# A transformer layer with routed experts on one core: shared accumulators, maxima turned at once, work moved between GpSimd, VectorE, ScalarE and TensorE

### What is the reference?

```python
x = x + attention(layernorm(x))            # 16 heads of 8, causal, q and k normalised per head, then rope
x = x + experts(layernorm(x))
# attention, per head:
q, k = rope(layernorm(q) * gamma + beta), rope(layernorm(k) * gamma + beta)
attn = softmax(where(mask, q @ k.T / sqrt(8), -inf)); out = attn @ v; return concat(out) @ Wo.T + bo
# experts, per row: 4 groups of 4 experts; keep the 2 best groups, then the 2 best experts
scores = softmax(x @ gate_w.T); picked = top2(kept(scores + gate_b))
h = silu(x @ We1 + be1) * (x @ We3 + be3)  # 16 experts of width 64
y = sum over picked of scores[e] * (h[e] @ We2[e] + be2[e])
z = (silu(x @ ws1 + bs1) * (x @ ws3 + bs3)) @ ws2 + bs2   # shared experts, width 128
return y + z
```

### Which lines change?

- The value columns of a head are followed or led by nine columns of zeros, so that two groups of heads sum into one accumulator (18 rows per head in place of 9). It is copied out, turned and normalised once for two units; the rows of Wo are permuted to match.
- The maxima of a unit are laid out so that one transpose turns all 32 columns, in place of four of 8 columns.
- The inverse roots of the layer norms, but for the first and the last, go from VectorE to GpSimd; so does the addition of one to tanh from ScalarE, for chunks 0 to 2. The bf16 middle part goes from VectorE to ScalarE. GpSimd's scalar operations have two operators each.
- The group choice of the router compares all groups with each other, in fewer steps.
- For chunk 3 the experts use the function Silu (`moe_s`), then `moe_m` multiplies by the other factor; the gate's weights are split in three bf16 parts and spread over the partitions by matmuls (`comb3`, `cT3`, `wide`), without DRAM.
- ORDER is new throughout.

```diff
-WEIGHT_OF = ("moe_h", "moe_h", "moe_h", "moe_h_dve")
+LAST = NX - 1
+SPLIT = 3
+NORM_ON_DVE = (("norm", 0), ("norm2", NX - 1))
...
-moe_h_dve.3.6 moe_a.3.7 moe_y.3.3 moe_a.3.8 moe_g.3.7 moe_y.3.4 moe_y.3.5 moe_g.3.8 moe_h_dve.3.7 moe_y.3.6
-moe_h_dve.3.8 moe_y.3.7 moe_y.3.8 y_leave.3 yturn.3@5 final.3 store.3
...
+moeG.3.8@4 moe_s.3.7 wide.3.3@5 moe_h_dve.3.3 wide.3.4@2 moe_h_dve.3.4 moe_y.3.0 moe_y.3.1 moe_y.3.2 wide.3.5@5
+moe_h_dve.3.5 wide.3.6@1 moe_h_dve.3.6 moe_y.3.3 store.2 moe_y.3.4 moeL.3.7@5 moeL.3.8@1 moe_s.3.8 moe_m.3.7 moe_m.3.8
+moe_y.3.5 wide.3.7@5 wide.3.8@1 moe_h_dve.3.7 moe_h_dve.3.8 moe_y.3.6 moe_y.3.7 moe_y.3.8 y_leave.3 yturn.3@3 final.3
+store.3
 """
...
-        v_ones = sb("v_ones", [P, B, KT, H, VC])
-        mx_full = sb("mx_full", [P, 2, TPC, 2, 2])
-        mx_diag = sb("mx_diag", [P, 2, TPC, 2, 2])
-        negmax = sb("negmax", [P, TPC, 2, 2, 2], BF16)
-        maxT = sb("maxT", [8, 2, CH], BF16)
+        v_ones = sb("v_ones", [P, B, KT, H + 1, 2, VC])
+        mx_full = sb("mx_full", [P, 2, 2, 2, TPC])
+        mx_diag = sb("mx_diag", [P, 2, 2, 2, TPC])
+        negmax = sb("negmax", [P, 2, 2, 2, TPC], BF16)
+        maxT = sb("maxT", [8 * TPC, 2, P], BF16)
...
-                wb = w.bitcast(BF16)
-                for qt in range(TPC):
-                    src = negmax[:, qt, :, :, :].rearrange("p a r m -> p (a r m)")
-                    last = pe.transpose(wb[0:8, qt * P:(qt + 1) * P], src, ident_bf[:, :])
-                last.then_inc(work_full, 1)
+                src = negmax[:, :, :, :, :].rearrange("p a r m t -> p (a r m t)")
+                pe.transpose(w.bitcast(BF16)[0:8 * TPC, 0:P], src, ident_bf[:, :]).then_inc(work_full, 1)
...
-                if k == 0 and a >= 1:
-                    pe.wait_ge(o_ready, a)
+                if k == 0 and a >= 2 and g % 2 == 0:
+                    pe.wait_ge(o_ready, a // 2)
                 todo = [(kt, 2 * m + par, BANKS[s, i], col, cols, q0) for i, pieces in enumerate(bursts_of(c)[k])
                         for m, kt, col, cols, q0 in pieces for par in range(2)]
                 for kt, j, n, col, cols, q0 in sorted(todo):
-                    last = pe.matmul(acc[32 * j:32 * j + VC, q0:q0 + cols], v_ones[:, b, kt, G * g + j, :],
-                                     probs[:, n % P_RING, j % 2, col:col + cols], start=(kt == 0),
-                                     stop=(k == len(bursts_of(c)) - 1), tile_position=(0, 32 * j),
+                    at = 2 * VC * (G * g + j) + VC * (1 - g % 2)
+                    own_then_zeros = v_ones[:, b, kt, :, :, :].rearrange("p h z v -> p (h z v)")[:, at:at + 2 * VC]
+                    last = pe.matmul(acc[32 * j:32 * j + 2 * VC, q0:q0 + cols], own_then_zeros,
+                                     probs[:, n % P_RING, j % 2, col:col + cols], start=(kt == 0 and g % 2 == 0),
+                                     stop=(k == len(bursts_of(c)) - 1 and g % 2 == 1), tile_position=(0, 32 * j),
                                      skip_group_check=True)
...
+            def combine_parts_turn(x):
+                w = fill("cT3", x).bitcast(BF16)
+                pe.wait_ge(comb3_ready, 1)
+                for t in range(TPC):
+                    last = pe.transpose(w[0:SPLIT * E, t * P:(t + 1) * P], comb3[:, t, :, :].rearrange("p s e -> p (s e)"),
+                                        ident_bf[:, :])
+                last.then_inc(work_full, 1)
+
+            def weights_over_rows(x, n):
+                w = fill("wide", (x, n))
+                pe.wait_ge(work_read_act, frees("act", turned("cT3", x)))
+                pe.matmul(w, pick[:, unit(n), :], comb3T[:, :], start=True, stop=True).then_inc(work_full, 1)
...
+                    if x == LAST:
+                        pe.wait_ge(u_read, at + 1)
+                    else:
+                        pe.wait_ge(gate_done, at + 1)
+                elif x == LAST:
+                    pe.wait_ge(work_read_dve, frees("dve", turned("wide", (x, n))))
...
+            def middle_part(kind, x):
+                which = int(kind == "kT")
+                act.wait_ge(work_read_dve, frees("dve", turned(kind, x)))
+                if x >= 1:
+                    wait_stacked(act, x - 1, 1)
+                act.copy(parts[:, which, 1, :], resid[:, which, :]).then_inc(part_mid, 1)
...
-                act.wait_ge(act_t, 2 * at + 1)
-                act.activation(t, t, ACT.Copy, bias=1.0).then_inc(act_t, 1)
+
+            def moe_silu(x, n):
+                at = UNITS * x + n
+                act.wait_ge(work_full, turned("moeG", (x, n)))
+                if n < V_RING:
+                    act.wait_ge(gate_done, at - V_RING + 1)
+                else:
+                    act.wait_ge(u_read, at - V_RING + 1)
+                act.activation(mv[:, at % V_RING, :], wbank("moeG", (x, n)), ACT.Silu,
+                               bias=b1[:, unit(n):unit(n) + 1]).then_inc(work_read_act, 1)
...
-            def leave(a):
-                act.wait_ge(pv_done, max(s for s, (q, _) in enumerate(BURSTS) if q == a) + 1)
-                if a >= 1:
-                    act.wait_ge(work_full, turned("oT", a - 1))
+            def leave(n):
+                act.wait_ge(pv_done, max(s for s, (q, _) in enumerate(BURSTS) if q == 2 * n + 1) + 1)
+                if n >= 1:
+                    act.wait_ge(work_full, turned("oT", n - 1))
...
+            def norm_rstd(kind, x):
+
+                which = int(kind == "norm2")
+                pool.wait_ge((norm_stats, norm2_stats)[which], x + which)
+                y = seed_pool[:, 0:TPC].bitcast(F32)
+                v, t, h = [nr_pool[:, i, 0:TPC] for i in range(3)]
+                r = rstd[:, which, x, :]
+                link(pool.tensor_scalar(v, mean_var[:, which, x, :, 1], 1.0, EPS, ALU.mult, ALU.add))
+                link(pool.tensor_scalar(seed_pool[:, 0:TPC], v.bitcast(I32), -0.5, RSQRT_SEED, ALU.mult, ALU.add))
+                link(pool.tensor_scalar(v, v, -0.5, 0.0, ALU.mult, ALU.add))
+                for step in range(3):
+                    link(pool.tensor_tensor(t, y, y, ALU.mult))
+                    link(pool.tensor_tensor(h, t, v, ALU.mult))
+                    link(pool.tensor_scalar(t, h, 1.0, 1.5, ALU.mult, ALU.add))
+                    link(pool.tensor_tensor(y if step < 2 else r, y, t, ALU.mult))
+                link(pool.tensor_tensor(t, mean_var[:, which, x, :, 0], r, ALU.mult))
+                pool.tensor_scalar(shift[:, which, x, :], t, -1.0, 0.0, ALU.mult, ALU.add
...
+                elif kind == "moe_one":
+                    at = UNITS * arg[0] + arg[1]
+                    pool.wait_ge(act_t, at + 1)
+                    t = mh[:, at % T_RING, :]
+                    pool.tensor_scalar(t, t, 1.0, 1.0, ALU.mult, ALU.add).then_inc(one_added, 1)
...
-                    last = dve.bn_aggr(mean_var[:, t, :], stats[:, t, :])
+                    last = dve.bn_aggr(mv_x[:, t, :], stats[:, which, x, t, :])
+                if (kind, x) not in NORM_ON_DVE:
+                    last.then_inc((norm_stats, norm2_stats)[which], 1)
+                    return
...
-                dve.wait_ge(work_read_dve, frees("dve", turned(kind, x)))
-                if x >= 1:
-                    wait_stacked(dve, x - 1, 1)
-                dve.tensor_copy(parts[:, which, 1, :], resid[:, which, :]).then_inc(part_mid, 1)
...
+            def normalise(n):
+                x, pair = n // (NG // 2), n % (NG // 2)
+                dve.wait_ge(work_full, turned("oT", n))
+                if pair == 0 and x:
+                    dve.wait_ge(work_full, turned("onT", x - 1))
+                w = wbank("oT", n).rearrange("p (n v) -> p n v", v=32)[:, :, 0:2 * VC].rearrange("p n (e v) -> p n e v", e=2)
+                r = rden[:, n % 2, :, :, :]
                 link(dve.reciprocal(r, w[:, :, :, HD:HD + 1]))
-                dst = o_norm[:, :, G * HD * g:G * HD * (g + 1)].rearrange("p t (j d) -> p t j d", j=G)
-                last = dve.tensor_tensor(dst, w[:, :, :, 0:HD], r.broadcast_to([P, TPC, G, HD]), ALU.mult)
...
-                two_largest(gsm[:, 0, :, :], rank[:, E - NGRP:E].unsqueeze(1).broadcast_to([P, TPC, NGRP]), NGRP,
-                            [gsm[:, 1 + i, :, :] for i in range(4)], (red[:, 3, :], red[:, 4, :]), gsm[:, 5, :, :])
-                link(dve.tensor_scalar(gsm[:, 6, :, :], gsm[:, 5, :, :], -MASKED, MASKED, ALU.mult, ALU.add))
-                per = [gsm[:, i, :, :].rearrange("p t g -> p (t g)") for i in (5, 6)]
-                link(dve.tensor_tensor(grouped(lg[:, 4, :, :]), grouped(lg[:, 3, :, :]), wide(per[0], E // NGRP), ALU.mult))
-                link(dve.tensor_tensor(grouped(lg[:, 5, :, :]), grouped(lg[:, 4, :, :]), wide(per[1], E // NGRP), ALU.add))
+                v = gsm[:, 0, :, :]
+                other = v.unsqueeze(2).broadcast_to([P, TPC, NGRP, NGRP])
+                own = v.unsqueeze(3).broadcast_to([P, TPC, NGRP, NGRP])
```

(111 more changed lines are left out.)

290 lines of the change are left out of this document (135 added, 155 removed).

### Where does the old version spend its time?

One profiled execution on the slowest core, in us unless ns is written; L12 is line 12 of the kernel. 1 busy time (PEld: TensorE's weight loads), 2 busy tenths in 40 slices (PEclk: granted clock), 3 DMA queues, 4 the chain that ended last, 5 costly groups with the idle time before them and its releaser, 6 DMA issues.

```text
span 414.9 us, 8178 instructions
## 1 busy us (share of the span) xinstructions
PE 352.3 (85%) x2999; PEld 153.8 (37%) x2999; DVE 314.9 (76%) x619; ACT 267.0 (64%) x395; POOL 151.3 (36%) x182
## 2 busy tenths in 40 slices
PE   2563388998989899999889999889887899999994
PEld 2332144554544343435223433224323242444431
DVE  4899998878899963789988977698998741265753
ACT  2543226775777874786782398767667689974850
POOL 0408967869401685001458100000000002664532
PEclk9865859999999999999999999999989999999999
DMA  3994004004100093300026000000000006300190
GB/s 95 223 181 128 24 16 139 5 2 116 43 3 1 3 207 75 104 2 0 1 73 135 28 2 3 2 2 1 2 2 4 2 2 130 78 0 0 30 202 25
DMA packets 26424, 21.69 MB, mean 52 GB/s; under 512 B 9201, under 2 KB 22162, under 8 KB 26322
## 3 DMA queue, kind: packets, MB, share of 16 engines
q1 hardware_dynamic: 24994, 20.12, 21.2%
q10 hardware_dynamic: 1392, 1.05, 1.0%
HBM read 13.56 MB, written 1.18 MB: 36 GB/s over the span
## 4 chain that ended last, share of the span: by engine, by line
PE 45%; DVE 35%; ACT 6%; issue 6%; DMA 3%; POOL 2%; SPq 2%; DVEq 0%; ACTq 0%; POOLq 0%
PE psum L687 14%; PE psum L666 8%; DVE mx_diag L1072 7%; DVE mx_full L1072 6%; PE psum L733 5%; PE psum L614 5%; PE psum L640 4%; PE psum L722 4%; ACT probs L795 4%; PE psum L596 4%; DVE mv L1144 2%; DVE nr L1012 2%; POOL mh L994 2%; DVE nr L1011 2%; DMA comb_b<-combine_scratch 2%
## 5 line engine op out<-in xcount | busy, mean ns | idle before, releaser
L795 ACT ACTIVATE probs<-psum 128x1024 f32<-128x1024 f32 x144 | 141.0, 1021 | 51.1 <-PE psum L614 29.9
L1072 DVE TENSOR_REDUCE mx_diag<-psum 128x4 f32<-128x512 f32 (+2 forms) x96 | 95.7, 1038 | 19.0 <-PE psum L640 17.9
L1072 DVE TENSOR_REDUCE mx_full<-psum 128x2 f32<-128x1024 f32 x64 | 75.6, 1217 | 16.9 <-PE psum L640 16.7
L994 POOL TENSOR_TENSOR mh<-mh,mv 128x512 f32<-128x512 f32 x36 | 45.2, 1269 | 93.0 <-DVE mv L1144 93.0
L687 PE MATMUL psum<-probs,v_ones 128*9 128x512 f32 (+3 forms) x768 | 77.4, 492 | 0.5 <-ACT probs L795 0.4
L722 PE MATMUL psum<-x2T,w 128*128 128x512 f32 x144 | 69.1, 606 | 1.5 <-ACT mv L832 0.8
L666 PE MATMUL psum<-q_st,k_st 64*128 64x512 bf16 (+3 forms) x384 | 53.8, 327 | 11.8 <-ACT probs L795 6.0
L640 PE MATMUL psum<-k_st,q_st 62*128 62x512 bf16 (+3 forms) x384 | 58.2, 337 | 4.1 <-ACT probs L795 2.5
L614 PE MATMUL psum<-masks 64*128 64x128 bf16 (+2 forms) x896 | 51.0, 213 | 11.8 <-DVE mx_diag L1072 9.2
L614 PEld LDWEIGHTS psum<-masks 64*128 64x128 bf16 x896 | 32.3, 95 | 45.6 <-DVE mx_diag L1072 23.2
L1144 DVE SCALAR_TENSOR_TENSOR mv<-psum,b,mv 128x512 f32<-128x512 f32 x36 | 26.3, 746 | 30.1 <-ACT mh L844 30.0
(11 more groups left out here) (146 smaller groups left out, 381.3 us busy)
## 6 DMA issues: line engine op xcount, KB each, us to landing
comb_b<-combine_scratch SPq DMA_DIRECT2D x32, 256.0 KB, 5.7
q_st<-parts SPq DMA_DIRECT2D x24, 128.0 KB, 2.3
k_st<-parts SPq DMA_DIRECT2D x18, 128.0 KB, 2.5
w<-in_We SPq DMA_DIRECT2D x3, 512.0 KB
k_st<-in_c_pad SPq DMA_DIRECT2D x2, 512.0 KB, 8.9
out<-xs SPq DMA_DIRECT2D x4, 256.0 KB, 2.3
xs<-in_x SPq DMA_DIRECT2D x3, 256.0 KB, 10.9
k_st<-parts ACTq DMA_DIRECT2D x6, 128.0 KB, 2.7
```

The source lines that it names most:

```text
L795: act.activation(probs[:, n % P_RING, :, :], wpair("scores", (s, i)), ACT.Exp, scale=SCALE).then_inc(exp_done, 1)
L994: pool.tensor_tensor(t, t, mv[:, at % V_RING, :], ALU.mult).then_inc(gate_done, 1)
L1072: dve.tensor_reduce(dst[:, a % 2, qt, :, pairs[0]:pairs[0] + nm], w, AX.X, ALU.max, negate=True).then_inc(max_free, 1)
```

### How fast was the old version?

| what | before |
|---|---|
| time, median of 3 | 418.56 us (415.84 to 419.45) |
| span of the profiled execution | 414.9 us |
| TensorE (PE) busy | 352.3 us, 85% |
| VectorE (DVE) busy | 314.9 us, 76% |
| ScalarE (ACT) busy | 267.0 us, 64% |
| GpSimd (POOL) busy | 151.3 us, 36% |
| chain that ended last | PE 45%, DVE 35%, ACT 6%, issue 6%, DMA 3% |
| DMA | 21.69 MB, 26424 packets |

### What was predicted before the run?

The prediction took different engines to bound the kernel in turn: VectorE at the start, TensorE in the middle, a chain passing between engines at the end. Gains of 6 + 8 + 5 = 19 us from 418.56 gave 399.5 us, range 386 to 412.

### Faster or slower?

Faster: a run takes 6.7% less time than it did.

The kernel became faster: 388.8 us (388.36 to 390.18, 4 runs) against 417.2 us (414.33 to 419.45, 4 runs), a ratio of 0.9334 (95% interval 0.9286 to 0.9381). The profiled execution has a span of 386.7 us, 28.2 us less than before.

What follows compares the result with a forecast made beforehand.

Steps and rivals of the forecast that it cites:

- Start, 6 us from roots taken off VectorE: Start of the kernel: three layer norms' inverse roots leave VectorE for GpSimd, up to 9.7 us ahead of first maxima; 6 us counted.
- Middle, 8 us from TensorE's transposes: Long middle: fewer transposes of maxima (4.8 us) and half as many accumulators leaving (5.4 us) relieve TensorE; 8 of 10.2 counted.
- End, 5 us from Silu and weights spread by TensorE: Last 15 us: Silu and spreading by TensorE shorten elementwise steps and the weights' way through DRAM; 5 us gained.
- The rival, 27 passes of 1.27 us on GpSimd that TensorE waits for: GpSimd's added passes over 128x512 cost 34 us; TensorE's queue waits for 24, giving 423.5 us; chance of slower 0.09.

### Why was the prediction right, and which terms were off?

The forecast was 399.5 us, range 386 to 412, from 6 us at the start, 8 in the middle and 5 at the end. Measured were 388.8 us, inside the range and 10.7 us below the forecast: a gain of 28.4 us where 19 were forecast. The direction and the range came true, but one of the three terms was wrong, the others were off in size, and the new order, without which the changed operations were no gain (436.9 us), was in none of them. That the total lies in the range is partly luck.

The main cause of the outcome is that TensorE stands still less and has less to do, in a new order that fits the new operations. Its idle time after the first 60 us fell from 32.7 to 14.9 us and its work over the span from 352.3 to 340.4 us. In one stretch, from 260 to 340 us, it was idle 12.0 us before and 0.9 us after. Neither half does this alone: the changed operations in the old order took 436.9 us, the old operations in the new order 444.4 us, both more than the 417 us before. In both, stages had to be placed by rule, so the share of the order as such stays open. In the first, the placing of the roots on GpSimd let the first exp start at 79.2 us only, against 64.4 us; without these 14.8 us it would still take about 422 us, an estimate. What single operations are worth in the new order is measured: 9.9 us for the second norm's roots off VectorE, 9.8 us for the last chunk's experts, 5.9 us for the addition of one off ScalarE, 3.7 us for the transposes.

- **Start, 6 us from roots taken off VectorE: wrong.** With the three roots of the first layer norm back on VectorE the kernel took 389.0 us, the same. The first exp does start 6.0 us earlier than before (64.4 against 70.4 us), but with these roots on VectorE it still started at 64.3 us, with all the old operations in the new order at 61.0 us, and TensorE's idle time from 60 to 100 us did not fall (4.7 us, before 3.7). The step that failed read the 9.7 us that chunk 3's root spanned as VectorE time that would go ahead of the first maxima. In the changed kernel the chain of the start runs through a load that lands at 24.8 us and the moving of the parts by DMA, VectorE is busy only 32.8 of the first 60 us, and the first reduction of maxima begins at 48.9 us, before at 50.2 us. Nor is the root 9.7 us long: chunk 1's took 2.8 us (14.94 to 17.78 us of the kernel before), and chunk 3's was stretched, with steps of 1.0 to 2.3 us in place of 0.17, while GpSimd ran operations with two inputs beside it: the subtraction of parts from 39.0 us, the rope's products of 2.35 and 1.97 us from 41.2 us on. The Trainium skill's page "SBUF — State Buffer" ("SBUF: two separate sides") says that VectorE and GpSimd lock one pair of ports in turn, for a whole instruction, among other cases when VectorE reads two SBUF inputs and GpSimd reads SBUF too. The trace agrees: in the changed kernel steps of 128x4 on GpSimd take 1.18 us beside VectorE's rope products of 1.2 us, and 0.20 us once these are over.
- **Where the roots do pay: missed.** The roots of the second norm stand between maxima. With these three on VectorE, right behind their statistics, the kernel took 398.7 us. TensorE stopped twice, for 3.5 and 3.6 us. It was busy 0.90 us of the 4 us from 173 to 177 us and then got a clock of 0.50, the lower of its two levels (1.2 of 2.4 GHz). By the page "TensorE: Matmul & The Clock Gate" of the Trainium skill ("What's actually happening") an array that was idle runs at 1.2 GHz until it has been busy again. The trace agrees: the clock was 0.50 up to 182 us and 1.00 in the next 8 us. With all roots on VectorE at the places where GpSimd has them, it took 414.8 us.
- **Middle, 8 us from TensorE's transposes: right in kind, too large for them, and incomplete.** They shrank by 8.4 us in the rows, not by 10.2. The mis-sized step took a quarter of the maxima's 6.4 us for a quarter of the transposes: four in a row overlapped and took 0.40 us together (6.4 us for 16 times four), and the one that replaces them takes 0.23 us, so 2.7 us went and not 4.8. Doing as many again cost 3.7 us of time. But the relief of ScalarE, which the sum left out, was worth 5.9 us: with the addition of one back on it the kernel took 394.7 us.
- **End, 5 us from Silu and weights spread by TensorE: right in kind, half of what was measured.** With the last chunk's experts as in the others it took 398.6 us, so the term is 9.8 us, for both parts together. The forecast counted only TensorE's idle time of the last 15 us. In that run TensorE had 0.97 us of work in 8 us, while the weights came through DRAM and an elementwise step of the old silu followed, and then the clock was 0.57 for the next 5 us.
- **The rival, 27 passes of 1.27 us on GpSimd that TensorE waits for: did not come.** A pass takes 0.62 us, 16.7 us in all, half of what was feared, and TensorE's idle time fell all the same. Putting the passes back on ScalarE made the kernel slower (394.7 us), not faster.

The four named undoings cost 29.3 us one by one, but parts overlap: the two smaller ones and the second norm's roots, with a cast moved back to VectorE, cost 14.7 us together, not 19.5. Half as many copies of accumulators, the shorter copies of turned maxima and the shorter group choice were never taken back by themselves. So the close match of 29.3 with the measured 28.4 us isn't a breakdown of it.

### What carries over to other kernels?

Where several engines take turns, don't price an operation by its length but by what stands behind it in its engine's queue: three roots of the same kind cost nothing at the start and 9.9 us between the maxima. Look for stretches where TensorE is a little idle and give them its independent work, and watch for stops such as those of 3.5 us seen here, as the slower clock behind them can cost nearly as much again (6.3 us more idle and 4.6 us more busy time in the run with the second norm's roots on VectorE). After operations have moved between engines, an old order can turn their gain into a loss (436.9 us, where the kernel before took 418.4 and the new order 388.8), so don't judge them without a new order.

### What did the runs show of the hardware?

- A small operation can take six or seven times its length beside the other engine of VectorE and GpSimd: 128x4 steps on GpSimd 1.18 us in place of 0.20, and on VectorE 1.22 in place of 0.17, each beside a product of the other that reads two SBUF tensors.
- A GpSimd scalar operation on 128x128 float32 took 553 ns with one operator (before) and 303 ns with two (after), in the same place of the same root.
- After stops of TensorE of 3.6 and 4.0 us the granted clock was 0.50, also while it was fully busy: for 5 us with the second norm's roots on VectorE (177 to 182 us), for 9 us with all roots there (130 to 139 us).
- Value columns of 18 in place of 9 left 768 products at 490 ns each (492 before).
